# GpSimd's additions of beta and its pieces of the first weights, moved within its program

**Profile.** How to read it: one execution, slowest core, us unless ns; L and a number is a source line. 1 busy time by engine, 2 the same in 40 slices (tenths; PEclk the granted TensorE clock), 3 DMA queues, 4 the chain that set the end, 5 groups by cost and what they waited for, 6 DMA issues and landing times.

```text
span 485.4 us, 10072 instructions
## 1 busy us (share of the span) xinstructions
PE 415.0 (85%) x2203; PEld 347.0 (71%) x2204; DVE 263.3 (54%) x601; ACT 200.8 (41%) x358; POOL 140.0 (29%) x122
## 2 busy tenths in 40 slices
PE   7879101089799999999999999999999999999990
PEld 4767001068688888888888888888888888888870
DVE  4987999435455654555465344754754365543430
ACT  3335638016334542563454234454543345432320
POOL 3692673777331121111112112111211211121121
PEclk9766755589899999999999999999999999999996
DMA  7649721755543532355354211552452134121111
GB/s 216 189 121 324 192 86 62 196 153 202 164 119 72 155 110 33 80 146 119 76 141 121 38 25 22 139 143 65 114 167 65 22 67 127 22 33 22 12 15 18
DMA packets 39105, 50.83 MB, mean 105 GB/s; under 512 B 5707, under 2 KB 33971, under 8 KB 39091
## 3 DMA queue, kind: packets, MB, share of 16 engines
q1 hardware_dynamic: 26323, 36.18, 24.0%
q0 software_dynamic: 7152, 9.34, 12.3%
q10 hardware_dynamic: 5616, 5.15, 4.1%
HBM read 33.95 MB, written 16.72 MB: 104 GB/s over the span
## 4 chain that ended last, share of the span: by engine, by line
PE 77%; DVE 9%; DMA 5%; issue 3%; POOL 2%; ACT 1%; SPq 1%; ACTq 0%; POOLq 0%
PE bank L1305 44%; PE bank L1326 14%; PE bank L1328 7%; PE bank L1315 7%; DVE act L592 2%; PE bank L1218 2%; PE bank L1290 2%; POOL slots L510 2%; DMA x_sb<-in_x 1%; DVE x_sb L648 1%; DMA slots<-rows,idx 1%; DVE stats L656 1%; DVE stats L579 1%; DMA out<-y_sb,y_idx 1%; DMA ctxT<-slots 1%
## 5 line engine op out<-in xcount | busy, mean ns | idle before, releaser
L1305 PE MATMUL bank<-w,tokT_hi 128*128 x624 | 173.6, 400 | 4.0 <-DVE tokT_lo L910 3.4
L539 POOL DMA_INDIRECT out<-y_sb,y_idx x39 | 61.4, 1575 | 290.7 <-DVE y_sb L935 279.6
L1305 PEld LDWEIGHTS bank<-w,tokT_hi 128*128 128x128 f32 x624 | 113.5, 191 | 26.5 <-issue 5.2
L919 DVE TENSOR_TENSOR act<-gated,bank 128x512 f32<-128x512 f32 x78 | 53.4, 685 | 133.0 <-ACT gated L1101 132.9
L1326 PE MATMUL bank<-w,aT_hi 128*128 x312 | 119.7, 418 | 0.9 <-DVE y_sb L935 0.9
L1101 ACT ACTIVATE gated<-bank 128x512 f32<-128x512 f32 x78 | 46.6, 597 | 139.1 <-PE bank L1305 136.0
L1305 PE MATMUL bank<-w,tokT_lo 128*128 x312 | 97.3, 393 | 0.0
L1328 PE MATMUL bank<-w,aT_lo 128*128 x312 | 87.7, 281 | 0.0
L1305 PEld LDWEIGHTS bank<-w,tokT_lo 128*128 128x128 f32 x312 | 59.1, 190 | 12.6
L1326 PEld LDWEIGHTS bank<-w,aT_hi 128*128 128x128 f32 x312 | 58.8, 188 | 11.5 <-issue 1.1
L348 DVE TENSOR_TENSOR w<-raw,w x45 | 53.1, 1221 | 22.5 <-ACT w L341 22.1
(11 more groups left out here) (166 smaller groups left out, 310.9 us busy)
## 6 DMA issues: line engine op xcount, KB each, us to landing
raw<-in_L_ffn_w_gate_up SPq DMA_DIRECT2D x32, 512.0 KB
raw<-in_L_ffn_w_down SPq DMA_DIRECT2D x16, 512.0 KB
slots<-empty SPq DMA_DIRECT2D x1, 5031.0 KB, 22.2
ctxT<-slots ACTq DMA_DIRECT2D x39, 129.0 KB, 2.1
x_sb<-in_x SPq DMA_DIRECT2D x4, 512.0 KB, 6.3
out<-x_sb SPq DMA_DIRECT2D x8, 256.0 KB, 2.4
out<-y_sb,y_idx POOLq DMA_INDIRECT x39, 3.8
ctx_sb<-in_ctx SPq DMA_DIRECT2D x1, 616.0 KB
```

Source lines behind the costliest of these rows:

```text
L539: pool.indirect_dma_start(out=out, out_offset=bass.IndirectOffsetOnAxis(ap=y_idx[:, s:s + 1], axis=0), in_=y_sb[:, s, :], in_offset=None, ...
L919: dve.tensor_tensor(act[:, h, :], gated[:, h, :], ps_u[h][:, :], ALU.mult).then_inc(act_set, 1)
L1305: ins = pe.matmul(ps[:, :], tokens[:, s, k, :], w.rearrange("p a g d -> p (a g) d"), start=(k == 0 and tokens is tokT_hi and part == 0), s ...
```

**Starting point.**

| what | us |
|---|---|
| median of 3 runs (lowest, highest) | 483.97 (482.93, 487.54) |
| the profiled execution's own time | 487.49 |
| span of the profiled execution | 485.4 |
| TensorE busy (share of the span) | 415.0 (85%) |
| VectorE busy | 263.3 (54%) |
| ScalarE busy | 200.8 (41%) |
| GpSimd busy | 140.0 (29%) |
| share of TensorE in the chain that ended last | 77% |

**Reference program.**

```python
x = x + xattn(layernorm(x), ctx, ctx, mask, gamma, beta)
x = x + ffn(layernorm(x), w_gate, w_gate_up, w_down)

def xattn(q, k, v, mask, gamma, beta):
    logits = jnp.einsum('bsd,btd->bst', q, k) / jnp.sqrt(d_k)
    attn = softmax(jnp.where(mask == 0, NEG, logits))
    x = jnp.einsum('bst,btd->bsd', attn, v)
    mu, var = mean(x), mean(square(x - mu))
    return (x - mu) * rsqrt(var + EPS) * gamma + beta

def ffn(x, w_gate, w_gate_up, w_down):      # E, K = 8, 2; F = 1024
    gate_probs = softmax(x @ w_gate)
    # the two largest are kept and divided by their sum
    gu = jnp.einsum('bsd,edh->ebsh', x, w_gate_up)
    g, u = jnp.split(gu, 2, axis=-1)
    expert_out = jnp.einsum('ebsf,efd->ebsd', silu(g) * u, w_down)
    return jnp.einsum('bse,ebsd->bsd', gate_probs, expert_out)
```

**Patch.** GpSimd waits until all eight batches of queries are normalised and then adds beta eight times without a pause. Its three low parts of the first expert's pieces move from between those additions to behind the last product with gamma, ahead of its own two residual sums. No other engine's program changes.

```diff
             pool.wait_ge(beta_in, 16)
 
-            with pool.Fori(0, RAW) as i:
-                split_low(pool, i)
-                add_beta(i)
-            for b in range(RAW, B):
+            pool.wait_ge(q_set, B)
+            for b in range(B):
                 add_beta(b)
             pool.wait_ge(gamma_in, 16)
 
@@
             for b in range(2, B):
                 times_gamma(b)
 
+            with pool.Fori(0, RAW) as i:
+                split_low(pool, i)
             for b in range(B - OWN, B):
                 pool.wait_ge(gamma_done, b + 1)
                 pool.tensor_tensor(two(x_sb, b)[:, :, 0:D], two(rows, b)[:, :, 0:D], two(x_sb, b)[:, :, 0:D],
```

**Forecast.** Ahead of the expert blocks it took chains of waits, no full engine, to bind the kernel, with lost start time staying lost; 484 + 13.3 (first indirect write later) + 0.7 = 498 us, range 493 to 503 us.

**Effect.** Run time went up by 2.4%.

| | median us | lowest to highest | runs |
|---|---|---|---|
| before | 486.91 | 482.93 to 493.57 | 10 |
| changed | 498.65 | 493.14 to 506.72 | 10 |

The changed kernel is slower: ratio 1.0238, 95% interval 1.0183 to 1.0293.

A forecast was written before the change was run, and what follows sets the result against it.

The forecast's parts named there:

- The path that carries the loss: Low part, pieces 3 to 5, fill, GpSimd's first indirect write: fill lands at 95 us, write 13.3 us later than 81.67.
- 64.6 + 8.2 = 72.8 us: SyncE's fill issue: first low part ready at about 64.6 us, then two piece steps of about 4.1 us; 34.39 before.
- The gain: VectorE's last three query pairs lose their excess beside GpSimd (3.63 against 0.74 us); 3 us counted for the chain.
- ScalarE's late splits and GpSimd's own late sums: Ahead of the first indirect write: splits of pieces 3 to 5 and residual sums come later but hide under the wait.
- The writes of x1 beside the first rows: Held back behind the fill, they share the DMA engines with the first rows: 0 to 2 us more.
- The other side: Fill lands before rows are ready, or blocks take the delay back; only freed queries count: 481 us; within 1% 0.04.

**Why the prediction was right, and which of its terms were off.**

The main cause of the outcome: SyncE issues the 5 MB fill of the slots behind the loads of pieces 3 to 5, these wait for GpSimd's low parts, and so the late splits moved the fill's issue from 34.39 to 75.78 us and its landing to 97.3 us, where GpSimd's first indirect write stood waiting 15.6 us for it. Held back alone in the kernel before, the fill brought a ratio of 1.0241, the change 1.0238.

- The forecast was 498 us, slower by about 14 us over the 484 us then known. Measured were 498.65 us, and the kernel before at 486.91 us over ten runs, so the loss is 11.7 us (8.9 to 14.3 by the ratio's interval). That the total was met within 1 us is partly luck: the base was 3 us too low and the loss 2 us too large.
- The path that carries the loss was right, and so was its length: from the last product with gamma to the first indirect write 32.8 us were forecast (62.2 to 95), and it took 32.6 (16.5 before).
- The fill was to be issued at 64.6 + 8.2 = 72.8 us. It was 75.78: the last product with gamma ended 3 us later than forecast, while the stretch from the first low part on was 8.0 us, near the forecast (67.8 to 75.78). Landing took 21.5 us, 22.2 forecast. The first write was forecast at 95 us and came at 97.57.
- The gain was to be 3 us, as VectorE's last queries would no longer run beside GpSimd. The mechanism is there: a pair takes 0.73 us where it took 3.63. In the profiled execution (4 us over the median) next to nothing came of it: the last product with gamma ended at 64.99 us against 65.21. ScalarE still waited for the third piece of weights (its split began at 26.79 us, 26.30 before), so the exponentials came only 0.1 us earlier, and TensorE's lead of 1.4 us behind the last queries shrank to 0.2 as its clock reached 1.00 (2.4 GHz) later (stretch, length, PE busy, instructions, granted clock, DMA share, GB/s; before, then changed):

```profile
42.00:44.00 2.00, 2.00 (x6) 0.55 1.09 267
44.00:46.00 2.00, 1.75 (x11) 1.00 1.09 307
```

```profile
42.00:44.00 2.00, 2.00 (x6) 0.50 0.00 0
44.00:46.00 2.00, 1.96 (x9) 0.67 0.00 0
```

- Over the other runs the gain may well have come. From the last product with gamma to the first product of an expert the changed kernel took 15.5 us more than before (48.98 against 33.46), but it lost only 11.7 us by the ratio, which leaves about 4 us of gain ahead of that. The same sum gives 3 us with the fill put ahead of the pieces (7.8 us more, 1.0100) and 3 us with the splits moved to the idle time behind the additions (1.2 us more, 0.9955). That is an estimate from one profiled execution each, with intervals of about 2.5 us on each ratio: argued, not shown.
- ScalarE's late splits and GpSimd's own late sums were to hide under the wait. They did. The forecast did not name a third delay: at their new place the splits slow VectorE's residual sums (2.83 us for one that took 0.72). It hid too, as the weights were ready 10 us ahead of the fill's landing. With the fill put ahead of the pieces these delays came into the open, and the kernel was still 1.0% slower than before.
- The writes of x1 beside the first rows were to cost up to 2 us, of which the sum took 0.7 without a working. From the first indirect write to TensorE's first product of an expert it took 16.4 us, 17.0 before: that term was nothing.
- The other side, a fill that lands early enough and a time of 481 us (0.994 of 484), did not come in the changed kernel. With the splits behind the additions of beta the fill did land early enough, and the kernel took 488.07 us, 0.9955 (0.9906 to 1.0005) of the kernel before.

**What to carry to other kernels.**

Before work is moved on an engine that looks idle, follow its semaphore to the last queue that waits for it, and list what stands behind that wait in the queue's program: here three splits of 2.5 us each held a 21.5 us transfer that had nothing to do with them. A transfer with slack costs nothing until its landing passes the moment at which its consumer could start (10 us late: no wait for it; 41 us late: a wait of 15.6 us, and the kernel 2.4% slower), so work out that one moment and not a price for each microsecond. A transfer that needs nothing late should stand ahead of those that wait: with the fill ahead of the pieces about half of the loss was gone although GpSimd's splits stayed late. Look also at what the other engines do at the new place: the splits left VectorE's queries alone (0.73 us in place of 3.63) and slowed its residual sums instead (2.83 us in place of 0.72), a cost that the wait for the fill covered.

**What the runs showed that was not expected.**

TensorE's clock in the attention stage rose at different moments in kernels whose TensorE work is the same, and moved all that follows. The windows view (stretch, its length, PE busy, instructions, granted clock, DMA share, GB/s) of TensorE in the kernel before, and then with the fill alone held back:

```profile
45.00:50.00 5.00, 4.75 (x25) 1.00 1.10 330
50.00:55.00 5.00, 0.70 (x4) 0.90 1.07 251
```

```profile
45.00:50.00 5.00, 4.96 (x14) 0.50 0.00 0
50.00:55.00 5.00, 5.00 (x15) 0.50 0.01 2
```

At 1.00 (2.4 GHz) TensorE does 25 instructions in these 5 us, at 0.50 (1.2 GHz) 14. It was busy all the time from 35 to 45 us in both, and nearly so behind that. In the profiled execution with the additions of beta not held back the clock was at 1.00 from 35 us. So the end of the last product with gamma lay between 59.4 and 71.2 us over the six profiled executions, a spread as large as the effect under study. What decides the moment was not tried, and with one profiled execution of each kernel it is open whether it goes with the kernel or with the execution.

The first indirect write followed VectorE's weights by 1.1 us in the kernel before (80.61 to 81.67), but by 3.4 us with the fill early (82.75 to 86.16) and with the splits behind the additions (80.32 to 83.69), with no releaser in the trace ("issue"). The cause stays open.
